# A decoder layer on eight cores: work moved between VectorE, ScalarE and GpSimd, orders of issue redrawn, the limit of three outstanding weight transfers dropped

### Which function is being tuned?

```python
# x: (16, 128, 256), ctx: (16, 128, 256); all float32
x = layernorm(x + attn(x))                  # gated cumulative mixer, then SwiGLU, d 256, hidden 1024
x = layernorm(x + xattn(x, ctx))            # below
x = layernorm(x + ffn(x))                   # top 2 of 8 experts, LoRA of rank 16 on one shared FFN of 1024

def xattn(h, cond):                         # 16 query heads, 8 key heads of 128
    n  = ln(h)
    q  = ln(fp8_linear(n, wq));  qx = ln(fp8_linear(n, wqx))     # input divided by a scale, clipped, rounded to bf16, then to fp8
    k  = ln(fp8_linear(n, wk));  v  = fp8_linear(n, wv)
    kx, vx = split(cond @ w_kv_x.T); kx = ln(kx)
    cat = concat(gqa(q, k, v), gqa(qx, kx, vx))                  # softmax(q k / sqrt(128)) v
    return fp8_linear(cat, wproj)
```

### What does the change do?

Seven normalisations of the probabilities (units 7, 9, 10, 12 to 15) go from GpSimd to ScalarE. The sums before the fp8 rounding, the low parts, the head norms and the copies of v are dealt out anew, the wait before the reciprocal is on the unit two before instead of one before, SyncE no longer holds back the fourth transfer, and the order of the transfers, their slots, and the lists of all engines are redrawn.

```diff
-IN_FLIGHT = 3
-TRANSFERS = [("x", 0), ("qkv", 0), ("qkv", 1), ("vx", 0), ("ctx", 0), ("kx", 0), ("vec", 0), ("q", 1), ("q", 0), ("out", 0), ("ug", 0),
-    ("ug", 1), ("ug", 2), ("v", 0), ("ug", 3), ("out", 1), ("k", 0), ("q", 3), ("k", 1), ("vx", 1), ("q", 2), ("v", 1), ("kx", 1),
+TRANSFERS = [("x", 0), ("qkv", 0), ("qkv", 1), ("ctx", 0), ("vec", 0), ("kx", 0), ("vx", 0), ("q", 0), ("k", 0), ("ug", 1), ("ug", 0),
+    ("out", 0), ("q", 2), ("ug", 2), ("ug", 3), ("out", 1), ("q", 1), ("v", 0), ("q", 3), ("vx", 1), ("v", 1), ("k", 1), ("kx", 1),
...
-LOWS = {"dve": [("q", 0, 0), ("q", 0, 1), ("q", 1, 0), ("q", 1, 1), ("k", 0, 0), ("k", 0, 1), ("q", 3, 1), ("q", 3, 0), ("k", 1, 0),
-    ("k", 1, 1), ("q", 2, 0), ("q", 2, 1), ("v", 1, 1), ("v", 1, 0), ("q", 4, 1), ("q", 4, 0), ("q", 5, 1), ("q", 7, 0), ("q", 7, 1),
-    ("q", 5, 0), ("q", 6, 0), ("proj", 3, 1), ("proj", 5, 1), ("proj", 2, 0), ("proj", 3, 0), ("proj", 2, 1), ("proj", 4, 0)], "pool":
-    [("v", 0, 0), ("v", 0, 1), ("q", 6, 1), ("proj", 5, 0), ("proj", 4, 1), ("proj", 6, 1), ("proj", 6, 0)]}
+LOWS = {"dve": [("q", 0, 1), ("k", 0, 0), ("v", 0, 0), ("q", 2, 1), ("q", 1, 1), ("q", 1, 0), ("q", 3, 0), ("q", 3, 1), ("k", 1, 1),
+    ("v", 0, 1), ("v", 1, 1), ("q", 4, 0), ("q", 4, 1), ("q", 5, 1), ("q", 7, 0), ("q", 5, 0), ("q", 6, 1), ("q", 6, 0), ("proj", 4, 1),
+    ("proj", 4, 0)], "pool": [("q", 0, 0), ("q", 2, 0), ("k", 0, 1), ("k", 1, 0), ("v", 1, 0), ("q", 7, 1), ("proj", 5, 1), ("proj", 5,
+    0), ("proj", 2, 0), ("proj", 3, 1), ("proj", 6, 1), ("proj", 2, 1), ("proj", 3, 0), ("proj", 6, 0)]}
...
-APPLIED = {"dve": [("kx", 0, 0), ("k", 0, 0), ("q", 1, 0), ("q", 2, 0), ("k", 0, 1), ("k", 1, 1), ("q", 4, 1), ("q", 6, 0), ("kx", 1,
-    1)], "act": [("kx", 0, 1), ("q", 0, 0), ("k", 1, 0), ("q", 3, 0), ("kx", 1, 0), ("q", 0, 1), ("q", 1, 1), ("q", 2, 1), ("q", 4, 0),
-    ("q", 7, 0), ("q", 3, 1), ("q", 5, 0), ("q", 5, 1), ("q", 6, 1), ("q", 7, 1)]}
-KEPT_V = {"dve": [("vx", 1, 1), ("vx", 1, 0), ("v", 0, 1), ("v", 1, 1)], "act": [("vx", 0, 0), ("vx", 0, 1), ("v", 0, 0), ("v", 1, 0)]}
-CAT_SUMS = {"dve": [0, 2, 3, 4, 5, 6, 8, 9, 13, 14, 15], "pool": [1, 7, 10, 11, 12]}
-FRONT_SUMS = {"dve": [(0, 0), (1, 0), (1, 1)], "pool": [(0, 1)]}
+APPLIED = {"dve": [("kx", 0, 1), ("kx", 0, 0), ("k", 0, 0), ("q", 1, 0), ("q", 2, 0), ("k", 0, 1), ("q", 1, 1), ("k", 1, 1), ("q", 7,
+    0), ("q", 4, 1), ("q", 5, 1), ("q", 6, 0), ("kx", 1, 1)], "act": [("q", 0, 0), ("k", 1, 0), ("q", 3, 0), ("kx", 1, 0), ("q", 0, 1),
+    ("q", 2, 1), ("q", 4, 0), ("q", 3, 1), ("q", 5, 0), ("q", 6, 1), ("q", 7, 1)]}
+KEPT_V = {"dve": [("vx", 1, 0)], "act": [("vx", 0, 0), ("vx", 0, 1), ("vx", 1, 1), ("v", 0, 0), ("v", 0, 1), ("v", 1, 0), ("v", 1, 1)]}
+CAT_SUMS = {"dve": [0, 1, 2, 3, 4, 5, 8, 7, 9, 10, 11, 13, 14, 15], "pool": [6, 12]}
+NORMALISED = {"dve": [], "act": [7, 9, 10, 12, 13, 14, 15], "pool": [0, 1, 2, 3, 4, 5, 6, 8, 11]}
+FRONT_SUMS = {"dve": [(0, 0), (0, 1), (1, 0), (1, 1)], "pool": []}
...
-                for n, c in enumerate(TRANSFERS):
-                    if n >= IN_FLIGHT:
-                        earlier = TRANSFERS[n - IN_FLIGHT]
-                        if earlier in others:
-                            sp.wait_ge(others[earlier][1], 16)
-                        else:
-                            wait_loaded(sp, earlier)
+                for c in TRANSFERS:
...
+                def normalise(act, n):
+                    act.wait_ge(recip_done, n + 1)
+                    for h in range(UNIT):
+                        done = act.activation(probs[:, n % 2, h, :], probs[:, n % 2, h, :], ACT.Copy, scale=precip[:, n % 2, h:h + 1])
+                    done.then_inc(p_normed["act"], 1)
...
                 def reciprocal(dve, n):
                     dve.wait_ge(exp_done, n + 1)
-                    wait(dve, p_normed, n - 1)
+                    if n >= 2:
+                        wait_normalised(dve, n - 2)
```

More of the change, by code:

```diff
@@ L464, in wait_cat_sum, with wait_normalised, rows_and_scale @@
             eng.wait_ge(cat_sum[by], CAT_SUMS[by].index(n) + 1)
+        def wait_normalised(eng, n):
+            for by, units in NORMALISED.items():
+                if n in units:
+                    eng.wait_ge(p_normed[by], units.index(n) + 1)
+        def rows_and_scale(n):
+            return probs[:, n % 2], precip[:, n % 2, :].unsqueeze(2).to_broadcast([P, UNIT, P])
         def front_rows(tensor, pair):
@@ L858, in _ @@
-                turn_heads(pe, ("q", 5, 0))
-                project(pe, ("kx", 1, 1))
+                turn_heads(pe, ("q", 4, 1))
+                project(pe, ("kx", 1, 1))
+                score(pe, 8)
+                turn_heads(pe, ("q", 5, 0))
+                weigh(pe, 6)
+                turn_heads(pe, ("q", 7, 0))
+                project_out(pe, 2)
                 score(pe, 9)
                 turn_probs(pe, 7)
+                project(pe, ("q", 7, 1))
+                turn_probs(pe, 8)
@@ L873, in _ @@
                 weigh(pe, 8)
-                turn_heads(pe, ("q", 5, 1))
-                project(pe, ("q", 7, 1))
+                turn_probs(pe, 10)
                 project_out(pe, 5)
-                turn_probs(pe, 10)
                 score(pe, 12)
+                turn_heads(pe, ("kx", 1, 1))
+                project_out(pe, 6)
+                turn_probs(pe, 11)
+                weigh(pe, 9)
+                score(pe, 13)
                 turn_heads(pe, ("q", 6, 1))
-                weigh(pe, 9)
@@ L972, in _ @@
                 change(pe, 11)
-                expert_out(pe, 9)
+                low_out(pe, 0)
+                turn_choice(pe, 1)
                 down(pe, 10)
                 plain(pe, 12)
+                base(pe, 12)
+                down(pe, 11)
+                expert_out(pe, 9)
                 plain(pe, 13)
-                base(pe, 12)
+                base(pe, 13)
+                change(pe, 12)
                 expert_out(pe, 10)
-                down(pe, 11)
-                base(pe, 13)
-                low_out(pe, 0)
-                change(pe, 12)
                 expert_out(pe, 11)
@@ L1174, in _ @@
                 gate(act, 7)
-                head_apply(act, ("kx", 0, 1))
+                split_high(act, ("q", 1))
                 gate(act, 8)
-                split_high(act, ("k", 0))
-                split_high(act, ("q", 3))
-                gate(act, 9)
-                gate(act, 10)
-                scale_in(act, 0, 0)
-                gate(act, 11)
-                split_high(act, ("k", 1))
-                scale_in(act, 0, 1)
-                keep_heads(act, ("kx", 0, 1))
+                gate(act, 9)
+                split_high(act, ("v", 0))
+                scale_in(act, 0, 0)
+                gate(act, 10)
+                gate(act, 11)
+                scale_in(act, 0, 1)
+                split_high(act, ("q", 3))
                 gate(act, 12)
@@ L1188, in _ @@
                 keep_v(act, ("vx", 0, 1))
-                split_high(act, ("q", 2))
-                keep_heads(act, ("kx", 0, 0))
-                head_apply(act, ("q", 0, 0))
-                split_high(act, ("v", 1))
-                gate(act, 14)
-                gate(act, 15)
-                keep_heads(act, ("k", 0, 0))
-                keep_heads(act, ("q", 0, 0))
-                keep_heads(act, ("q", 1, 0))
-                load_table(act, ACT.Exp)
+                split_high(act, ("k", 1))
+                head_apply(act, ("q", 0, 0))
+                gate(act, 14)
+                keep_heads(act, ("kx", 0, 1))
+                gate(act, 15)
+                load_table(act, ACT.Exp)
+                keep_heads(act, ("q", 0, 0))
+                keep_heads(act, ("k", 0, 0))
+                split_high(act, ("v", 1))
+                keep_heads(act, ("q", 1, 0))
+                keep_heads(act, ("kx", 0, 0))
                 exponent(act, 0)
-                head_apply(act, ("k", 1, 0))
                 scale_in(act, 1, 0)
@@ L1203, in _ @@
                 keep_heads(act, ("q", 2, 0))
-                keep_v(act, ("v", 0, 0))
+                keep_v(act, ("vx", 1, 1))
+                head_apply(act, ("k", 1, 0))
+                head_apply(act, ("q", 3, 0))
                 exponent(act, 1)
-                keep_heads(act, ("k", 1, 0))
-                head_apply(act, ("q", 3, 0))
                 head_apply(act, ("kx", 1, 0))
                 split_high(act, ("q", 4))
-                keep_heads(act, ("q", 3, 0))
-                keep_probs(act, 1)
-                keep_v(act, ("v", 1, 0))
-                head_apply(act, ("q", 0, 1))
-                split_high(act, ("q", 5))
-                keep_heads(act, ("q", 0, 1))
-                split_high(act, ("q", 7))
-                head_apply(act, ("q", 1, 1))
+                head_apply(act, ("q", 0, 1))
+                split_high(act, ("q", 7))
+                keep_probs(act, 0)
+                keep_heads(act, ("k", 0, 1))
+                keep_v(act, ("v", 0, 0))
```

(169 more changed lines are left out.)

493 lines of the change are left out of this document (214 added, 279 removed), and 12 rows, old and new, of tables (PROJECTED, TURNS).

### What does the profiler show before the change?

The page is one execution under the profiler, slowest core; times in us unless marked ns, Lnnn a source line. Parts: engine busy times, 40 slices in busy tenths (PEclk is TensorE's granted clock), DMA queues, the critical chain, the costliest instruction groups (busy, mean ns, idle before and its releaser), DMA issues.

```text
span 196.7 us, 3832 instructions; the slowest of 8 cores (192.0 to 196.7 us)
## 1 busy us (share of the span) xinstructions
PE 178.9 (91%) x1088; PEld 148.7 (76%) x1088; DVE 155.8 (79%) x448; ACT 123.7 (63%) x360; POOL 94.4 (48%) x139
## 2 busy tenths in 40 slices
PE   5899889999999899999899989978988699999990
PEld 5564479798785578888788788967977589999970
DVE  0049656697999999999999999999998946775473
ACT  2346347696899989997998667677542423344330
POOL 2031057604465484687879457772751304513221
PEclk9999999999999999999999999999999969999997
DMA  5997999259900590630300000039500002000001
GB/s 134 251 230 217 265 285 301 118 155 274 318 3 2 165 347 26 199 122 3 107 0 0 5 2 0 0 67 358 167 5 0 0 9 101 2 2 0 3 0 53
DMA packets 6355, 21.12 MB, mean 107 GB/s; under 512 B 704, under 2 KB 1088, under 8 KB 6336
## 3 DMA queue, kind: packets, MB, share of 16 engines
q1 hardware_dynamic: 6336, 20.89, 34.5%
HBM read 20.62 MB, written 0.26 MB: 106 GB/s over the span
## 4 chain that ended last, share of the span: by engine, by line
PE 28%; DVE 22%; POOL 15%; DMA 15%; issue 14%; ACT 3%; POOLq 0%; SPq 0%; DVEq 0%; ACTq 0%
DMA raw<-in_q 6%; POOL head_rstd L1361 5%; PE region L561 5%; POOL probs L1373 4%; DMA raw<-in_qkv 3%; DMA raw<-in_ug 3%; PE region L683 3%; DVE head_stats L1640 3%; DVE catq L1727 2%; DMA raw<-in_kx 2%; PE turn L361 2%; DVE qn L1658 2%; PE p_last L639 2%; DVE fy L1588 2%; PE region L710 2%
## 5 line engine op out<-in xcount | busy, mean ns | idle before, releaser
L1088 ACT ACTIVATE probs<-cum,negmax 128x128 f32<-128x128 f32 x64 | 22.9, 385 | 10.4 <-DVE negmax L1688 10.3
L1373 POOL TENSOR_TENSOR probs<-probs,precip 128x512 f32<-128x512 f32 x16 | 19.2, 1204 | 16.0 <-DVE precip L1693 15.9
L1361 POOL TENSOR_TENSOR head_rstd<-head_rstd,half_neg 128x4 f32<-128x4 f32 x24 | 25.8, 1076 | 2.0
L1360 POOL TENSOR_SCALAR head_rstd<-head_stats 128x4 f32<-128x4 f32 x24 | 5.8, 244 | 30.0 <-DVE head_stats L1640 29.7
L561 PEld LDWEIGHTS region<-yt,raw 128*128 128x128 f32 x128 | 15.7, 192 | 4.0 <-DMA raw<-in_ug 3.0
L1397 POOL TENSOR_TENSOR part<-act,weight 128x128 f32<-128x128 f32 x16 | 7.5, 480 | 23.1 <-ACT act L1147 12.3
L561 PE MATMUL region<-yt,raw 128*128 128x128 f32 x128 | 16.3, 277 | 1.9 <-DMA raw<-in_ug 1.9
L1070 ACT ACTIVATE qn<-region,head_shift,head_rstd 128x128 f32<-128x128 f32 x40 | 15.6, 513 | 2.7 <-DVE head_shift L1648 2.2
L361 PE MATMUL turn<-ident,qn 128*128 128x128 f32 x96 | 14.5, 276 | 0.9 <-ACT qn L1070 0.6
L1088 ACT ACTIVATION_READ_ACCUMULATOR probs<-cum,negmax 128x1 f32 x64 | 14.3, 224 | 0.0
L361 PEld LDWEIGHTS turn<-ident,qn 128*128 128x128 f32 x96 | 11.1, 140 | 4.0 <-DVE qn L1658 1.3
(11 more groups left out here) (237 smaller groups left out, 537.3 us busy)
## 6 DMA issues: line engine op xcount, KB each, us to landing
raw<-in_q SPq DMA_DIRECT2D x8, 512.0 KB, 5.5
raw<-in_proj SPq DMA_DIRECT2D x8, 512.0 KB, 5.3
raw<-in_ug SPq DMA_DIRECT2D x4, 512.0 KB, 5.5
raw<-in_w SPq DMA_DIRECT2D x4, 512.0 KB, 4.3
raw<-in_vx SPq DMA_DIRECT2D x2, 512.0 KB, 5.0
raw<-in_kx SPq DMA_DIRECT2D x2, 512.0 KB, 5.9
raw<-in_out SPq DMA_DIRECT2D x2, 512.0 KB, 6.1
raw<-in_v SPq DMA_DIRECT2D x2, 512.0 KB, 6.3
```

The source lines that it names most:

```text
L1088: done = act.activation(probs[:, n % 2, h, :], p_score[:, h, :], ACT.Exp, bias=negmax[:, n % 2, h:h + 1], accum_out=psums[:, n % 2, h:h + 1])
L1361: pool.tensor_tensor(rstd, rstd, half_neg[:, 0:UNIT], ALU.pow).then_inc(rooted, 1)
L1373: pool.tensor_tensor(probs[:, n % 2], probs[:, n % 2], precip[:, n % 2, :].unsqueeze(2).to_broadcast([P, UNIT, P]), ALU.mult).then_inc(p_n ...
```

### How long did it take before?

| | before |
|---|---|
| median of 3 runs | 199.12 us (198.59 to 208.61) |
| the profiled execution | 198.49 us |
| its span on the slowest core | 196.7 us |
| spans of the eight cores | 192.0 to 196.7 us |
| TensorE busy | 178.9 us (91%) |
| VectorE busy | 155.8 us (79%) |
| ScalarE busy | 123.7 us (63%) |
| GpSimd busy | 94.4 us (48%) |
| transfers | 21.12 MB, mean 107 GB/s |

### What did the forecast say?

VectorE was taken as the limit from 40 to 140 us, with transfers in the chain before that. 199.1 less 1 us each for shifted work, shorter waits and the front gave 196.1; 196.3 us was predicted, range 190 to 202.

### What happened to the run time?

Change in run time: -2.7%.

| | before | after |
|---|---|---|
| median | 199.31 us (4 runs) | 193.76 us (4 runs) |
| ratio, 95% interval | | 0.9729 [0.9691, 0.9768] |
| span of the slowest core | 196.7 us | 191.8 us |
| TensorE busy | 178.9 us | 177.5 us |
| VectorE busy | 155.8 us | 150.4 us |

The kernel is 2.7% faster, 5.5 us between the medians. Medians are over all runs of a kernel; the ratios leave out disturbed runs, so the two can disagree a little.

The account below looks back on a forecast made before the run.

Parts of the forecast that it names:

- The terms of 1 us each: Three gains of 1 us off 199.1 us: shifted work, shorter waits of TensorE and ScalarE, and an earlier front.
- The outcome named as the likeliest: Whole kernel: a time within 2% of before, chance 0.47, against 0.40 for faster and 0.13 for slower by over 2%.
- That VectorE is the limit from 40 to 140 us: From 40 to 140 us VectorE is busy 18.6 to 19.5 of every 20 us and bounds the kernel.
- That the shift of work gives 1 us: VectorE sheds low parts, copies and shifts, takes four head norms and four sums; net relief about 1 us.
- That GpSimd's balance is even and so of no consequence: GpSimd swaps seven normalisations of 1204 ns and four sums for seven low parts, about even, with 4 us spare per stage.
- That ScalarE can take the seven normalisations since it isn't the limit: Late units: ScalarE gains 4 us of work, in pieces of roughly 0.35 us, where 5 of every 20 us were free.
- One microsecond for shorter waits: TensorE's waits for probabilities and ScalarE's for maxima shrink by 1 us with the new order.
- One microsecond at the front: Without the limit of three transfers, gate weights could land 2 to 4 us sooner than 25.5 us; 1 us counted.
- The rival that thirteen open transfers delay the first weights: Front: shared bandwidth lands first weights some 6 us later than 8.4 us, giving 205 us; slower by over 2%: 0.13.

### Why the direction and the range were right and the size was not

**The main cause of the measured outcome is that VectorE no longer waits so often for GpSimd's large operations.** VectorE limits the attention stage, from the first to the last exponential. Its busy time there fell from 86.8 to 81.3 us, and the stage from 88.7 to 84.7 us, four of the 4.9 us that the slowest core gained. Counted one by one, thirteen of VectorE's operations before stood behind a large one of GpSimd, 7.1 us over their usual durations; after it is six, with 2.1 us. With seven multiplications of 128x512 on GpSimd that nothing reads, all of it was lost again: 198.96 us instead of 193.76, stage 89.2 us, VectorE 85.7 us busy. With seven powers of 128x4 instead, which keep GpSimd just as long, the kernel took 194.65 us, stage 86.9 us. So about half of what the multiplications cost the stage (2.3 of 4.5 us) is VectorE waiting for them; the rest comes with the powers too, as GpSimd's other large operations are put off and meet more of VectorE's, which was 2.0 us busier at the same idle time.

The Trainium skill, in "SBUF — State Buffer", section "Who interferes with whom", says that a VectorE instruction with two SBUF inputs contends with a GpSimd instruction that reads SBUF, and so does one in a two-port mode, and that contention is an exclusive lock, where the other blocks fully. The trace agrees for the multiplications: the rounding beside one took 1.41 us and ended 0.54 us after it, against 0.69 us otherwise, so nearly all its work came when GpSimd was done.

**The forecast as a whole.** The terms of 1 us each added up to 196.1 us, and 196.3 was forecast; 193.76 was measured, 5.5 us of gain by the medians where 2.8 was forecast. The outcome named as the likeliest, within 2% of before at 0.47, did not come. That the time still fell into a range 12 us wide (190 to 202 us) was partly luck, as the largest cause is in none of the three terms, and of the three only the one of the front came, larger, as reasoned.

**That VectorE is the limit from 40 to 140 us: right for the kernel before.** The stage followed VectorE's busy time in the kernel after and in four variants of it, with 3.3 to 3.5 us idle in each. In the kernel after TensorE is as full, busy for 82.1 of the 84.7 us, and no run tells which of the two holds the stage now.

**That the shift of work gives 1 us: this is the step that failed.** The counting was sound, as apart from three rounding groups VectorE's work is 132.8 us before and 133.0 after. But each operation was priced at its mean in the trace before, as if that were its own. Part of those means was waiting for GpSimd: three groups of alike operations of 128x512 in 16 bits took 442, 374 and 342 ns on average before, and 311, 286 and 286 after, 5.6 us over 60 operations. A single one took 0.28 us in either trace when nothing large ran on GpSimd. The trace before held the hint: three groups of equal size on one engine with unequal means, above the 0.26 us of the shortest single ones.

**That GpSimd's balance is even and so of no consequence: wrong as an argument.** Its busy time did stay (94.4 and 95.0 us). What counted was when and with what it is busy: from 120 to 140 us, where VectorE rounds unit after unit, it fell from 13.1 to 4.6 us, and the low parts that it took over come earlier.

**That ScalarE can take the seven normalisations since it isn't the limit: right only with the new lists.** The seven put on ScalarE in the kernel before, with its lists and tables kept, made it slower, 200.25 us, ratio 1.0114. VectorE was 2.7 us less busy in the stage and 3.2 us more idle, waiting for ScalarE and TensorE. The new lists with the normalisations left on GpSimd gave 198.76 us, no gain either. Neither half does anything alone; together they took 4 us from the stage. ScalarE's busy time rose by 4.0 us, as forecast, though each of the 28 new pieces took 0.43 us on average and not 0.35.

**One microsecond for shorter waits: the waits shrank, the gain is not seen.** ScalarE's waits for the maxima fell from 10.4 to 2.6 us in all, but it had not been the limit; the idle time of VectorE in the stage rose from 1.9 to 3.4 us.

**One microsecond at the front: undersized.** The slowest core entered the attention 1.9 us sooner, and with the limit of three put back the kernel took 196.28 us, 2.5 us more, with the last core entering at 57.6 us instead of 54.8. The mechanism was right: before, four transfers stood in line in the chain up to 25.5 us and a fifth from 41.0 to 47.1, and after it only one. The slow cores gained most, and the slowest counts. How much belongs to the dropped limit and how much to the new order of transfers is open: the kernel before with only its limit dropped entered the attention on its last core at 57.7 us, no sooner than with the limit (56.7 us), and its ratio of 0.989 rests on three of ten scattered runs.

**The rival that thirteen open transfers delay the first weights: did not happen.** The matmuls that wait for the first two pieces of weights started at 6.4 and 8.4 us before and at 6.6 and 8.5 us after (core 1).

**A loss that was not forecast:** what follows the last exponential takes 52.3 instead of 51.3 us on the slowest core, 50.6 instead of 49.8 on a core that kept its full clock. No run isolates it. Part of what the multiplications cost the kernel lies here as well: with them this part took 54.5 us on the slowest core, where the granted clock was 0.66 from 147 to 152 us and 0.50, which is 1.2 GHz, from 158 to 161.

### What carries over to other kernels?

Where VectorE is the limit, book a large elementwise operation of GpSimd at VectorE's cost too: whatever runs beside it with two inputs in SBUF, or in a fast 16-bit form, may stand until it ends. Compare the mean of a group with its shortest duration before using it as a price; the difference is waiting that a better placement gives back. And test a move of work together with the order it needs: here the move alone and the order alone were both worth nothing.

### What did the runs show of the hardware that was not expected?

A power of 128x4 on GpSimd takes 1.0 to 1.7 us, as long as a multiplication of 128x512, and did not lengthen what VectorE ran beside it (0.69 us for the rounding that took 1.41 beside the multiplication; 0.68 us for one beside an inverse root in the kernel before). By the Trainium skill, "SBUF — State Buffer", section "Who interferes with whom", a VectorE instruction with two SBUF inputs contends with a GpSimd instruction that reads SBUF, and the lock on the shared pair of ports is exclusive; for the power, which reads SBUF too, the measurement decides, and it shows no such hold. The 24 inverse roots of the head norms, 26 us of GpSimd, are of this kind, and in the kernels before and after no rounding, sum or low part of VectorE that ran beside one alone was lengthened by over 0.03 us; beside the nine multiplications, 10 us, two were.

Who starts first decides who pays, and the end is sharp. In each of the waits counted, VectorE's operation ended 0.15 us (one input, 16 bits), 0.28 us (sum in 16 bits) or 0.55 us (low part, or sum rounded to fp32r) after the one of GpSimd that it started behind. One that had started before or with it kept its own duration (0.26 to 0.29 us for the 16-bit ones), and GpSimd's multiplication then took up to 1.60 us instead of 1.04. The sixteen operations of VectorE that scale a result out of PSUM took 0.68 to 0.69 us each in the kernel before, whatever GpSimd did.

The same seven operations can hit different victims: in the kernel before the 16-bit operations with one input paid most (442 ns against 280 alone), in the kernel after with the normalisations back those with two (860 ns against 706), while the first of the others rose only to 340. A single group's mean is therefore no measure of the contention; VectorE's busy time in the stage is.
